# A graph attention layer on one core: scores taken from its rows, and rows and skip products moved

## The edit

The third attention's two score products are gone. The rows of chunk c (`rows3`) are made after the second attention's chunk c + 2, the last two after its last transposes. VectorE sums each row with `a3s` and `a3d` (`row_scores`), puts the sources' scores on diagonals (`dsc`), and TensorE spreads them over the partitions with a product by ones (`spread`). The skip products of chunks 0 and 1 and, in pieces between the coefficients, of chunk 2 run ahead of the neighbours' sums and stay open in PSUM; 3 and 4 run between the later sums. ScalarE takes over all copies out of "p" and "xt 6", and `EW2` is loaded ahead of `EW1`.

```diff
-            def turn(key, c, src, nk, who, k0=0):
-                u = psum.take(key, who)
+            def turn(key, c, src, nk, who, k0=0, slot_=None):
+                u = psum.take(key, who, slot=slot_)
...
-            def coefs(l, c):
-                u = psum.take(("p", l, c), "dve" if c % 2 else "act")
+            def spread(u, d):
+
+                for c in range(NT):
+                    for a, b in ([(c * P, (c + 1) * P)] if c < 4 else [(500, 512), (512, 625)]):
+                        ins = te.matmul(sl(u.slot, a, b), ones[0:P, :], d[:, c, a - c * P:b - c * P], start=True, stop=True)
+                ins.then_inc(u.sem, 1)
+
+            def coefs(l, c, slot_=None):
+                u = psum.take(("p", l, c), "dve" if c % 2 and l < 3 else "act", slot=slot_)
                 slot(u)
                 pe.wait_ge(num_ready, NT * (l - 1) + c + 1)
...
+            def rows3(c):
+                u = psum.take(("h3", c), "act")
+                slot(u)
+                pe.wait_ge(d_w3, 32)
+                pe.wait_ge(gat_out, 3 + 2 * c)
+                chain(sl(u.slot, 0, 512, P), [(x2T[:, k, cols(c)], W3C[:, 0, k, :]) for k in range(8)]).then_inc(u.sem, 1)
...
@@ -939,46 +954,66 @@
                 a2(c)
                 if c:
                     turn4(c - 1)
+                if c > 1:
+                    rows3(c - 2)
             turn4(NT - 1)
-
-
-            pe.wait_ge(wab_ready, 3)
-            pe.wait_ge(gat_out, 1 + 2 * NT)
-            scores(3, x2T, 8)
-            pe.wait_ge(d_w3, 32)
-            for c in range(NT):
-                u = psum.take(("h3", c), "act")
-                slot(u)
-                chain(sl(u.slot, 0, 512, P), [(x2T[:, k, cols(c)], W3C[:, 0, k, :]) for k in range(8)]).then_inc(u.sem, 1)
-            for c in range(NT):
-                coefs(3, c)
+            rows3(3)
+            rows3(4)
+
+
+            at3 = (1, 2, 0, 1, 2)
+
+            def skip(c, ks=range(8)):
+                if ks[0] == 0:
+                    for s, v in psum.free[at3[c]]:
+                        pe.wait_ge(s, v)
+                for k in ks:
+                    te.matmul(sl(at3[c], 0, 512, P), x2T[:, k, cols(c)], W3C[:, 1, k, :], start=k == 0, stop=False)
+
+            def neighbours(c):
+                u = psum.take(("a3", c), "act", slot=at3[c])
+                chain(sl(u.slot, 0, 512, P), [(PT[0:P, s, cols(c)], h3r[0:P, s, :]) for s in range(NT)]
+                      + [(onesr[0:34, 0:P], bb3r[:, :])], start=False).then_inc(u.sem, 1)
+
+            skip(0)
+            u = psum.take(("s", 3), "dve", slot=3)
+            slot(u)
+            pe.wait_ge(row_score, 1)
+            spread(u, dsc)
+            skip(1)
+            for c in range(NT):
+                coefs(3, c, 3)
+                if c < 4:
+                    skip(2, range(2 * c, 2 * c + 2))
             pe.wait_ge(br_ready, 3)
             for c in range(NT):
                 read(psum["p", 3, c])
-                read(psum["h3", c])
-
-            def turn5(c):
+
+            def turn5(c, slot_):
                 pe.wait_ge(xn_ready, 3 * NT + c + 1)
-                turn(("xt", 6, c), c, XN, 4, "dve" if c % 2 else "act")
+                turn(("xt", 6, c), c, XN, 4, "act", slot_=slot_)
 
             def logits2(c):
                 read(psum["xt", 6, c])
                 return chain(sl(0, 512 + 8 * c, 520 + 8 * c, P), [(XT2[:, k, cols(c)], wg[:, k, :]) for k in range(4)])
 
-            psum.held.add(0)
+            neighbours(0)
+            neighbours(1)
             lg = list(psum.free[0])
-            for c in range(NT):
-                u = psum.take(("a3", c), "act")
-                slot(u)
-                chain(sl(u.slot, 0, 512, P), [(PT[0:P, s, cols(c)], h3r[0:P, s, :]) for s in range(NT)]
-                      + [(x2T[:, k, cols(c)], W3C[:, 1, k, :]) for k in range(8)] + [(onesr[0:34, 0:P], bb3r[:, :])]).then_inc(u.sem, 1)
-                if c:
-                    turn5(c - 1)
-                if c == 2:
-                    for s, v in lg:
-                        pe.wait_ge(s, v)
-                if c > 1:
-                    logits2(c - 2)
+            neighbours(2)
+            turn5(0, 3)
+            skip(3)
+            neighbours(3)
+            turn5(1, 3)
+            for s, v in lg:
+                pe.wait_ge(s, v)
+            logits2(0)
+            skip(4)
+            neighbours(4)
+            turn5(2, 3)
+            logits2(1)
+            turn5(3, 0)
+            logits2(2)
             logits2(3)
 
 
@@ -992,13 +1027,12 @@
             for c in range(4):
                 read(psum["xt", 6, c])
             for e in range(2):
-                slot(psum.take(("up", e), "dve"))
+                slot(psum.take(("up", e), "dve", slot=1 + e))
                 up2(e, [(0, 500)])
-            turn5(4)
+            turn5(4, 3)
             ins = logits2(4)
             u = psum.take("logits2", slot=0)
             ins.then_inc(u.sem, 1)
-            psum.held.discard(0)
             psum.free[0] = [(lg_read, 2)]
             for e in range(2):
...
-                for c in range(NT):
-                    for a, b in ([(c * P, (c + 1) * P)] if c < 4 else [(500, 512), (512, 625)]):
-                        ins = te.matmul(sl(u.slot, a, b), ones[0:P, :], dg[:, j, c, a - c * P:b - c * P], start=True, stop=True)
-                ins.then_inc(u.sem, 1)
+                spread(u, dg[:, j, :, :])
...
-                i = full(("d", l))
-                ve.tensor_copy(sc[0:P, 1, :], sl(i, 0, NT, P)).then_inc(dve_read, 1)
-                read(psum["d", l])
+                if l < 3:
+                    i = full(("d", l))
+                    ve.tensor_copy(sc[0:P, 1, :], sl(i, 0, NT, P)).then_inc(dve_read, 1)
+                    read(psum["d", l])
+                else:
+                    read(psum["s", l])
...
-            dv.wait_ge(d_w3, 32)
+
+            def both_lrelu(c):
+                for k0 in (0, 4):
+                    read(psum["xt", 5, c, k0])
+                    lrelu(x2T[:, k0:k0 + 4, cols(c)])
+
+            def row_scores(c):
+
+                read(psum["h3", c])
+                for j, (a, o) in enumerate((("a3s", 9), ("a3d", 1))):
+                    if last[0]:
+                        dv.wait_ge(*last[0])
+                    last[0] = step(ve.tensor_tensor_reduce(out=scr[3][0:P, :], in0=h3r[0:P, c, :], in1=bv[a][0:P, :], scale=1.0,
+                                                           scalar=0.0, op0=ALU.mult, op1=ALU.add, accum_out=sc[0:P, o, c:c + 1]))
+
             for c in range(NT):
                 ln_psum(("a2", c), c, 1024, LN_G2 + c + 1)
-                if c < 4:
-                    for k in (2 * c, 2 * c + 1):
-                        score_products(3, W3C[:, 0, k, :], k)
-                else:
-                    score_spread(3, 8)
-                for k0 in (0, 4) if c else ():
-                    read(psum["xt", 5, c - 1, k0])
-                    lrelu(x2T[:, k0:k0 + 4, cols(c - 1)])
-            for k0 in (0, 4):
-                read(psum["xt", 5, 4, k0])
-                lrelu(x2T[:, k0:k0 + 4, cols(4)])
+                if c:
+                    both_lrelu(c - 1)
+                if c > 2:
+                    row_scores(c - 3)
+            both_lrelu(4)
 
 
             bias_low(bb3r[32:34, :], bb3[32:34, :], 3)
+            for c in (2, 3, 4):
+                row_scores(c)
+            dv.wait_ge(*last[0])
+            for c in range(NT):
+                ins = ve.tensor_scalar(dsc[:, c, :], ident[0:P, 0:P], sc[0:P, 9, c:c + 1], None, ALU.mult)
+            ins.then_inc(row_score, 1)
             scores(3)
             for c in range(NT):
                 numerators(3, c)
-            for c in (1, 3):
-                coefs_out(3, c)
-            for c in range(NT):
-                if c and c % 2 == 0:
-                    turned(("xt", 6, c - 1), c - 1, 4, XT2)
+            for c in range(NT):
                 read(psum["a3", c])
                 ln_stats(x3r, 512, c)
                 t = step(affine_lrelu(x3r, bv["g3"], bv["be3"], c, LN_G3 + 2 * c + 1))
...
+            def rows3(c):
+                i = full(("h3", c))
+                copy(h3r[0:P, c, :], sl(i, 0, 512, P)).then_inc(act_read, 1)
+
             for c in range(NT):
                 ln_out(("a2", c), x2r, c, 1024, LN_G2 + c + 1)
                 if c:
                     turn4(c - 1)
+                if c > 1:
+                    rows3(c - 2)
             turn4(NT - 1)
             bias_high(bb3r[:, :], bb3, d_bb3)
-            for c in range(NT):
-                exps(3, c)
-                i = full(("h3", c))
-                copy(h3r[0:P, c, :], sl(i, 0, 512, P)).then_inc(act_read, 1)
-            for c in (0, 2, 4):
+            rows3(3)
+            rows3(4)
+            exps(3, 0)
+            exps(3, 1)
+            for c in range(NT):
+                if c < 3:
+                    exps(3, c + 2)
                 coefs_out(3, c)
```

(46 more changed lines are left out.)

## The program it belongs to

```python
def gat_conv(x, edge_index, W, b, a_src, a_dst, n):
    ...
    h = x @ W
    s_src = h @ a_src
    s_dst = h @ a_dst
    e = jax.nn.leaky_relu(s_src[src] + s_dst[dst], 0.2)
    m = jax.ops.segment_max(e, dst, num_segments=n)
    ex = jnp.exp(e - m[dst])
    den = jax.ops.segment_sum(ex, dst, num_segments=n)
    coef = ex / den[dst]
    out = jax.ops.segment_sum(h[src] * coef[:, None], dst, num_segments=n)
    return out + b
...
x2 = gat_conv(x1, edge_index, W2, b2, a2s, a2d, n) + x1 @ Wsk2 + bsk2
x2 = lrelu(layer_norm(x2, g2, be2))                      # 625 x 1024
x3 = gat_conv(x2, edge_index, W3, b3, a3s, a3d, n) + x2 @ Wsk3 + bsk3
x3 = lrelu(layer_norm(x3, g3, be3))                      # 625 x 512
```

## Baseline

| | |
|---|---|
| median of 3 runs | 1114.46 us |
| profiled execution, its own time | 1119.18 us |
| its span | 1117.4 us |
| TensorE matmul busy | 1010.8 us (90%) |
| VectorE busy | 538.8 us (48%) |
| ScalarE busy | 396.7 us (36%) |
| GpSimd busy | 90.5 us (8%) |
| mean granted TensorE clock | 0.946 |

### One profiled run, no edit

The page is one execution under the profiler, slowest core; times in us unless marked ns, Lnnn a source line. Parts: engine busy times, 40 slices in busy tenths (PEclk is TensorE's granted clock), DMA queues, the critical chain, the costliest instruction groups (busy, mean ns, idle before and its releaser), DMA issues. The chain is left out here.

```text
span 1117.4 us, 12704 instructions
## 1 busy us (share of the span) xinstructions
PE 1010.8 (90%) x4931; PEld 658.5 (59%) x4931; DVE 538.8 (48%) x1131; ACT 396.7 (36%) x662; POOL 90.5 (8%) x83
## 2 busy tenths in 40 slices
PE   4888796999989999879997999989987869999998
PEld 1445442384544664568775656989986345544665
DVE  5668785522253312242114542787775732255571
ACT  4677574211111110201112232478864531221340
POOL 0000000000200230100000000233320000022000
PEclk9899999999999999978998899999997977999899
DMA  9489879640001040223752002122004000120001
GB/s 332 190 326 353 306 277 375 265 162 1 0 1 39 9 152 0 98 110 103 278 184 81 1 1 93 64 77 76 1 3 149 1 2 1 53 101 1 1 1 46
DMA packets 50646, 120.48 MB, mean 108 GB/s; under 512 B 4616, under 2 KB 18698, under 8 KB 50570
## 3 DMA queue, kind: packets, MB, share of 16 engines
q1 hardware_dynamic: 50042, 118.34, 28.9%
q10 hardware_dynamic: 528, 1.05, 0.3%
HBM read 118.10 MB, written 1.28 MB: 107 GB/s over the span
## 5 line engine op out<-in xcount | busy, mean ns | idle before, releaser
L385 PE MATMUL PS<-AR 128*125 128x512 f32 (+9 forms) x1626 | 486.1, 458 | 20.1 <-issue 11.3
L385 PEld LDWEIGHTS PS<-AR 128*128 128x128 f32 (+3 forms) x1626 | 257.6, 198 | 224.1 <-issue 213.0
L1734 ACT ACTIVATE AR<-PS 128x500 f32<-128x500 f32 (+6 forms) x67 | 38.5, 575 | 203.6 <-PE PS L385 117.2
L415 PE MATMUL PS<-AR 128*32 128x512 f32 x576 | 81.7, 624 | 23.8 <-DMA AR<-in_basis 23.7
L1737 ACT ACTIVATE AR<-iota,AR 125x625 f16<-125x625 f16 x119 | 86.4, 811 | 32.2 <-PE PS L469 32.1
L467 PE MATMUL PS<-AR 125*125 125x512 f16 (+9 forms) x425 | 62.4, 302 | 16.2 <-issue 8.9
L1155 DVE TENSOR_SCALAR AR<-iota,AR 125x625 f16<-125x625 f16 x165 | 60.5, 443 | 27.3 <-PE PS L469 27.2
L467 PEld LDWEIGHTS PS<-AR 125*125 125x125 f16 x425 | 45.7, 141 | 36.5 <-issue 28.2
L415 PEld LDWEIGHTS PS<-AR 128*32 128x32 f32 x576 | 18.7, 112 | 74.9 <-issue 52.2
L2173 POOL TENSOR_TENSOR whl<-AR,whh 128x512 fp32r<-128x512 f32 x32 | 46.6, 1477 | 90.1 <-ACT whh L1734 90.1
L1600 DVE TENSOR_TENSOR HMl<-AR,HMh 128x626 fp32r<-128x626 f32 x64 | 50.2, 823 | 5.2 <-ACT HMh L1734 5.2
(11 more groups left out here) (274 smaller groups left out, 1437.6 us busy)
## 6 DMA issues: line engine op xcount, KB each, us to landing
AR<-in_basis SPq DMA_DIRECT2D x80, 768.0 KB, 8.0
AR<-in_L_ffn_W SPq DMA_DIRECT2D x20, 1024.0 KB, 7.6
AR<-in_L_gnn_Wh SPq DMA_DIRECT2D x8, 512.0 KB, 3.8
AR<-in_L_gnn_Wh SPq DMA_DIRECT2D x16, 256.0 KB, 4.3
AR<-in_L_mix_W_qkv SPq DMA_DIRECT2D x1, 3072.0 KB, 11.2
AR<-in_L_gnn_root SPq DMA_DIRECT2D x2, 1024.0 KB, 14.6
AR<-in_WkvT SPq DMA_DIRECT2D x1, 2048.0 KB, 14.0
AR<-in_L_gnn_W SPq DMA_DIRECT2D x1, 2048.0 KB, 8.7
```

Of the source, the lines that this page charges most:

```text
L385: ins = te.matmul(o, l, r, start=start and i == 0, stop=stop and i == len(pairs) - 1)
L415: ins = te.matmul(CB[32 * j:32 * j + 32, :], Am[:, l, m, 16 * (n % 2):16 * (n % 2) + 32], ring[:, at // 3, at % 3, :], start=m == quarter[ ...
L1734: return se.activation(o, i, ACT.Copy, scale=scale)
```

## Expected

TensorE was taken to set the time around the change. The terms -24.1 - 4.4 - 8 - 2.8 + 1.4 + 3 + 3 sum to -32 us, so 1082 us was predicted, range 1072 to 1095.

## Timing with the edit

New time over old: 0.9669, so faster.

| | before | after |
|---|---|---|
| median | 1115.74 us (4 runs, 1109.99 to 1120.17) | 1075.94 us (4 runs, 1074.02 to 1082.09) |
| ratio | | 0.9669, 95% interval 0.9636 to 0.9701 |
| span of the profiled execution | 1117.4 us | 1074.8 us |
| TensorE matmul busy | 1010.8 us | 980.3 us |

The account below looks back on a forecast made before the run.

Parts of the forecast that it names:

- score products removed: Third attention: both score products leave TensorE's path, replaced by two short VectorE sums per chunk; 24.1 us less.
- idle time ahead of them: TensorE's idle time ahead of the third attention's score products goes, as rows 3 and 4 follow the last transposes; 4.38 us.
- idle time between the second attention's chunks: Rows 0 to 2 fill part of the 12.2 us that TensorE idled there; counted as 8 us less.
- half-clock passes of the rows: Third attention's rows start without half-rate passes behind the narrow products; 80 passes at 0.43 us, 2.8 us less.
- spread added: Third attention's scores spread by 12 new TensorE passes at about 0.11 us; 1.4 us more.
- waits on the way from rows to coefficients: Last rows to first coefficients: three skip products of 6.9 us hide most of the chain; 3 us of waits.
- coefficients in pieces between skip products: Third attention's coefficients made between pieces of a skip product; the prediction's sum has no term for it.
- waits in the last stage: Five normalizations, 42 us of VectorE, beside about 43 us of TensorE work; 3 us of new waits.
- The chain to the first coefficients: From the last rows through sums, spread, maxima, exponentials and numerators to the first coefficients; about 15 us.
- The slower outcome that the prediction named: Rearranged stretch at half clock: 160 passes at 0.85 instead of 0.43 us, 67 us more, about 1149 us; slower 0.02.

## Review

### Why the prediction was right, and where it was off

The forecast was 1082 us, 32 us less than before, in the range 1072 to 1095; measured were 1075.94 us, 39.8 us less, a ratio of 0.9669 (0.9636 to 0.9701). Of the 7.8 us between forecast and result 5.5 can be found in the traces below; the other 2.3 are within the spread of the runs (1074.02 to 1082.09 after).

**The main cause.** TensorE sets the time in this part, and the change takes work and idle time from it: two score products (24.1 us), the idle time ahead of them and between the second attention's chunks (4.4 and 9.3 us), and passes at the half clock (2.7 us). After the change it is idle for 3.1 of the 143.05 us between the second attention's first bias pass and the third attention's last transposes. The removal is worth its full length only since other work was put beside the way from the rows to the coefficients. Scores from the rows alone, with rows and skip products in the old places and all coefficients through one PSUM slot, took 3.9 us off that stretch; the whole change took 37.5 off it. Undoing only the move of the skip products cost 23.4 us, undoing only that of the rows 10.4, putting only the products back 22.8. The last three add up to more than the gain, as the removal and the skip products need each other: in the old order the products stood ahead of the rows, and the rows (37.0 us) covered what VectorE and ScalarE do toward the coefficients; scores made from the rows can only start behind them, and with nothing put there TensorE waits 3.4 us for the row sums and 8.4 us for the first numerator, and then runs the coefficients at the half clock.

How much the skip products are worth by themselves stays open. In the runs without them the coefficients still went through one PSUM slot, each chunk waiting 0.8 us for the copy of the one before it, while the kernel before the change takes the slots in turn. From rows of that kernel I estimate that about 10 of the 23.4 us belong to this, so some 13 to the skip products, and that the removal alone, with the slots in turn, would have been worth some 14 us and not 3.9. That it is worth less than its 24.1 us stands either way: with the coefficients and the first sum behind them as fast as before the change, it would be 16.7.

Point by point, in the same stretch of the two traces:

| step of the prediction | foretold | measured |
|---|---|---|
| score products removed | -24.1 | -24.1 |
| idle time ahead of them | -4.4 | -4.4 |
| idle time between the second attention's chunks | -8 | -9.3 |
| half-clock passes of the rows | -2.8 | -2.7 |
| spread added | +1.4 | +1.3 |
| waits on the way from rows to coefficients | +3 | +1.5 |
| coefficients in pieces between skip products | 0 | +0.2 |
| waits in the last stage | +3 | 0 |
| sum | -32 | -37.5 |

- The removal stands as foretold: 904.96 to 929.10 us of the old trace have no counterpart in the new one.
- Idle time between the second attention's chunks: foretold were 8 us, as a part of 12.2 us. These 12.2 us hold the 4.4 ahead of the products too, which the prediction counted beside them, so 8 was all of the rest, not a part. Chunks with their transposes took 35.96 us before; now they take 47.27 with three chunks of rows of 6.87 us in them, so 26.7 alone. The 9.3 us are more than the idle time: eight transposes after an idle spell took 1.93 us before, at the half clock, and 1.02 to 1.07 after, and transposes that came in two groups of four (0.65 us each) now run as one group of eight (1.07). Of the 9.3 us 1.8 are VectorE's, which lost its score weights there and got to the second chunk's statistics sooner; the prediction left that out. That the rest is filling and no faster pace was shown with the rows moved back alone: the chunks followed each other at 7.02 us, as before at 7.01.
- The step that was mis-sized is the 3 us of new waits in the last stage, and beside it the 3 us on the way to the coefficients. The last stage was priced from two sums that lay close, 42 us of VectorE and 43 of TensorE, with 3 us of collisions on top. The 43 is wrong: TensorE was busy 73.16 us in the last stage before, and less three skip products of 6.9 us that leaves 52 to 53; measured are 51.9. With 10 us between the two sums there was no reason for a collision, and there is none: TensorE is busy 51.80 of 51.80 us. VectorE starts 5.6 us behind it and ends 41.4 us later, 4.9 us before its result is asked for; its last chunk takes 6.4 us (991.32 to 997.70) where the first takes 8.5.
- On the way to the coefficients the skip products were foretold to hide most, and did: of the 30.0 us from the last rows to the first neighbours' sum TensorE has skip products for 20.6 and waits 1.5 for the first numerator; the wait of 0.9 us for the last copy was there before. The chain to the first coefficients was put at 15 us, with no row for it; with no skip products beside it, it took 13.3.
- The slower outcome that the prediction named, rows and skip products at the half clock, did not come: the granted clock is 1.00 from the second attention's chunks to the last coefficients, and 0.97 in the last stage. It is the old order that loses clock: 0.71 over the score products. With the skip products moved back (and one PSUM slot for the coefficients) it fell to 0.59 on the way to the coefficients.

The Trainium skill, page "TensorE: Matmul & The Clock Gate", section "A second HAM failure mode: psum-queue depth-cycling", tells of short idle spells between groups of matmuls that let the clock swing between its two levels. The trace with the skip products moved back agrees in part: groups of 10 passes, with 0.8 us of waiting for a copy out of the one PSUM slot between them, ran at 2.43 to 2.46 us instead of about 1.25. It shows no swing, though: after a wait of 8.4 us the first group already ran at the lower level, and so did the four behind it.

### What to carry to other kernels

Before work is taken off the busiest engine by a new order of operations, ask what then covers the serial chain of the other engines: if nothing does, the removal is worth far less than its length (3.9 us for 24.1 removed here, and at most 16.7 with the coefficients as fast as before) until independent work of the busy engine is put beside the chain. Products that only add into an accumulator and wait for nothing (here the skip products) are a good filler, and they pay twice here, as the clock stayed full beside them. When a part is put back to see what it was worth, look whether what was fitted to it goes back too: here the coefficients kept their one PSUM slot, and that blurs the value of the skip products. Idle time that a ring through other engines sets (7.0 us per chunk here) is filled, not shortened.

### What the runs showed of the hardware

- Idle time has a second price in the clock: with nothing beside the way to the coefficients and one PSUM slot for them, TensorE's own work on it slowed down, and it took 29.6 us without the 20.6 us of skip products and 30.0 with them. The first neighbours' sum behind it took 14.50 us, the next 11.42: 3.1 us, or about seven passes at the half rate.
- The clock can fall late: in the kernel with the score products put back, the last 12.3 us of the last stage, the same instructions as in the changed kernel, had a granted clock of 0.72, where the changed kernel has 0.86, and took 1.7 us longer. Nothing in the stretch differs but when it comes; what set it stays open.
- Two VectorE operations took 1.64 us each in the normalizations of chunks 0 to 3, while GpSimd made the low parts of weights (958.47 to 961.51 us for chunk 0 of the changed kernel), and 0.75 and 0.69 in the last chunk, where GpSimd was done. The Trainium skill, page "GPSIMD Engine Reference", section "Specifications", says that GpSimd shares its SBUF interfaces with VectorE and contends there with VectorE instructions that have two SBUF inputs; the trace agrees, as both operations have two.
